# The tail of a batched mixture-of-experts attention: rank 1's transposes and every second value product through the scores' banks, the rank sums on VectorE

### What is the reference?

```python
def expert_step(acc, params):
    qw, qb_, kw, kb_, vw, vb_, ow, ob_, g = params
    q = (x @ qw.T + qb_).reshape(B, S, H, Dh).transpose(0, 2, 1, 3)
    k = (x @ kw.T + kb_).reshape(B, S, H, Dh).transpose(0, 2, 1, 3)
    v = (x @ vw.T + vb_).reshape(B, S, H, Dh).transpose(0, 2, 1, 3)
    scores = jnp.einsum('bhqd,bhkd->bhqk', q, k) * scale
    p = jax.nn.softmax(scores, axis=-1)
    o = jnp.einsum('bhqk,bhkd->bhqd', p, v)
    o = o.transpose(0, 2, 1, 3).reshape(B, S, E) @ ow.T + ob_
    return (acc + o * g[..., None], None)
```

### Which lines change?

It touches only what is issued for the last cycle and after it. Rank 1's transposes of groups 125 to 127 go to `ps_s[0]` instead of `ps_t`. The values of groups 125 and 127 go to the two halves of `ps_s[1]` instead of `ps_v`. VectorE, not GpSimd, sums the ranks of groups 123 to 126, each right after a mask. TensorE's order is regrouped: both ranks' transposes one after the other, then a projection, then values; the values of 126 and 127 stand together, with two projections behind them. The last cycle projects two pairs instead of three, and the third comes after the transposes of group 125.

```diff
@@ -299,12 +299,8 @@
                 cycle(B - 2, p, B - 1, None, None)
             for p in range(PAIRS):
                 cycle(B - 1, p, None, None, None)
-            summed(LAST - 4, PAIRS - 5, B - 1)
             scaled(LAST, PAIRS - 1, 0)
-            summed(LAST - 3, PAIRS - 4, B - 1)
             scaled(LAST, PAIRS - 1, 1)
-            summed(LAST - 2, PAIRS - 3, B - 1)
-            summed(LAST - 1, PAIRS - 2, B - 1)
 
         @block.scalar
         def _(act):
@@ -390,11 +386,11 @@
                                bias=negmax[:, u * 4 + c:u * 4 + c + 1],
                                accum_out=den[:, u * 4 + c:u * 4 + c + 1]).then_inc(s["probs_ready"], 1)
 
-            def to_sbuf(n, p, r):
+            def to_sbuf(n, p, r, src=ps_tt):
 
                 act.wait_ge(s["pT_ps"], 2 * n + r + 1)
                 dst = probT[2 * (p % 2) + r][:, :].rearrange("p (i o q) -> p o i q", o=2, q=64)
-                act.activation(dst, ps_tt[:, :].rearrange("p (o i q) -> p o i q", o=2, q=64),
+                act.activation(dst, src[:, :].rearrange("p (o i q) -> p o i q", o=2, q=64),
                                ACT.Copy).then_inc(s["pT_ready"], 1)
 
             def cycle(b, p, q2, q1, q0):
@@ -469,7 +465,7 @@
                 cycle(B - 1, p, None, None, None)
             for n in (LAST - 2, LAST - 1, LAST):
                 for r in range(2):
-                    to_sbuf(n, n % PAIRS, r)
+                    to_sbuf(n, n % PAIRS, r, ps_s[0] if r == 1 else ps_tt)
 
         @block.vector
         def _(dve):
@@ -681,11 +677,11 @@
                 g4 = gate[:, bass.ds(4 * b, 4)].rearrange("p (r o t) -> p r o t", r=2, o=1).to_broadcast([128, 2, 2, 2])
                 dve.tensor_tensor(f4, f4, g4, ALU.mult).then_inc(s["fac_ready"], 1)
 
-            def masked(n, b):
+            def masked(n, b, bank=ps_v):
                 dve.wait_ge(s["pv_ps"], n + 1)
                 if not (isinstance(n, int) and n == 0):
                     dve.wait_ge(s["osum_ready"], n)
-                dve.tensor_tensor(o_m[:, :], ps_v[:, :], seq(mask, b, 2 * T), ALU.mult).then_inc(s["om_ready"], 1)
+                dve.tensor_tensor(o_m[:, :], bank[:, :], seq(mask, b, 2 * T), ALU.mult).then_inc(s["om_ready"], 1)
 
             def finished(b):
                 dve.wait_ge(s["out_ps"], b + 1)
@@ -817,12 +813,21 @@
                 cycle(B - 2, p, B - 1, None, None)
             for p in range(PAIRS):
                 cycle(B - 1, p, None, None, None)
+            def summed(n, p):
+                dve.wait_ge(s["om_ready"], n + 1)
+                dve.tensor_tensor(o_sum[:, p * T:(p + 1) * T], o_m[:, 0:T], o_m[:, T:2 * T],
+                                  ALU.add).then_inc(s["osum_ready"], 1)
+
             masked(LAST - 4, B - 1)
             factors(LAST, PAIRS - 1, B - 1)
+            summed(LAST - 4, PAIRS - 5)
             masked(LAST - 3, B - 1)
-            masked(LAST - 2, B - 1)
+            summed(LAST - 3, PAIRS - 4)
+            masked(LAST - 2, B - 1, ps_s[1][:, 0:512])
+            summed(LAST - 2, PAIRS - 3)
             masked(LAST - 1, B - 1)
-            masked(LAST, B - 1)
+            summed(LAST - 1, PAIRS - 2)
+            masked(LAST, B - 1, ps_s[1][:, 512:1024])
             finished(B - 1)
 
         @block.tensor
@@ -959,17 +964,17 @@
                 if r == 1 or exists(n - 1):
                     pe.wait_ge(s["pT_ready"], 2 * n + r)
 
-            def to_keys(n, p, r):
+            def to_keys(n, p, r, banks=ps_t):
 
                 for i in range(8):
                     h, c, j = i // 4, i // 2 % 2, i % 2
                     for o in HALVES:
-                        last = pe.transpose(ps_t[o // 64][:, i * 64:(i + 1) * 64],
+                        last = pe.transpose(banks[o // 64][:, i * 64:(i + 1) * 64],
                                             prob[2 * (p % 4) + r][o:o + 64, h * 512 + j * T + c * 128:h * 512 + j * T + (c + 1) * 128],
                                             ident[o:o + 64, o:o + 64])
                 last.then_inc(s["pT_ps"], 1)
 
-            def values(n, p, v_done):
+            def values(n, p, v_done, bank=ps_v):
 
                 pe.wait_ge(s["v_ready"], v_done)
                 for r in range(2):
@@ -978,7 +983,7 @@
                         if r == 1 and c == 1 and exists(n + 4):
                             keys_wait(n + 2, 0)
                         for h in range(2):
-                            last = pe.matmul(ps_v[64 * h:64 * h + 64, r * T:(r + 1) * T],
+                            last = pe.matmul(bank[64 * h:64 * h + 64, r * T:(r + 1) * T],
                                              v_m[p][:, c * 128 + 64 * h:c * 128 + 64 * h + 64],
                                              probT[2 * (p % 2) + r][:, h * 512 + c * T:h * 512 + (c + 1) * T],
                                              start=(c == 0), stop=(c == 1))
@@ -1068,7 +1073,7 @@
                 if final:
 
                     project_gates(b)
-                    project_pairs(b, range(PAIRS - 5))
+                    project_pairs(b, range(PAIRS - 6))
                 if exists(n - 4):
                     if final:
                         ps_v_emptied(n)
@@ -1131,29 +1136,37 @@
                 cycle(B - 2, p, B - 1, None, None)
             for p in range(PAIRS):
                 cycle(B - 1, p, None, None, None)
-            to_keys(LAST - 2, PAIRS - 3, 0)
+
+            rank1 = (ps_s[0][:, 0:512], ps_s[0][:, 512:1024])
+
+            def keys(n, r):
+                pe.wait_ge(s["scaled_ready"], 4 * n + 2 * r + 2)
+                if n > LAST - 2:
+                    pe.wait_ge(s["pT_ready"], 2 * (n - 1) + r + 1)
+                elif r == 0:
+                    pe.wait_ge(s["pT_ready"], 2 * (n - 1) + 2)
+                else:
+                    pe.wait_ge(s["probs_ready"], 4 * (2 * LAST + 1))
+                to_keys(n, n % PAIRS, r, rank1 if r == 1 else ps_t)
+
+            keys(LAST - 2, 0)
+            keys(LAST - 2, 1)
+            project_pairs(B - 1, range(PAIRS - 6, PAIRS - 5))
             pe.wait_ge(s["om_ready"], LAST - 3)
             values(LAST - 3, PAIRS - 4, LAST + 1)
-            keys_wait(LAST - 2, 1)
-            to_keys(LAST - 2, PAIRS - 3, 1)
+            keys(LAST - 1, 0)
+            keys(LAST - 1, 1)
             project_pairs(B - 1, range(PAIRS - 5, PAIRS - 4))
-            keys_wait(LAST - 1, 0)
-            to_keys(LAST - 1, PAIRS - 2, 0)
+            pe.wait_ge(s["probs_ready"], 4 * (2 * LAST + 2))
+            values(LAST - 2, PAIRS - 3, LAST + 1, ps_s[1][:, 0:512])
+            keys(LAST, 0)
+            keys(LAST, 1)
+            project_pairs(B - 1, range(PAIRS - 4, PAIRS - 3))
             pe.wait_ge(s["om_ready"], LAST - 2)
-            values(LAST - 2, PAIRS - 3, LAST + 1)
-            keys_wait(LAST - 1, 1)
-            to_keys(LAST - 1, PAIRS - 2, 1)
-            project_pairs(B - 1, range(PAIRS - 4, PAIRS - 3))
-            keys_wait(LAST, 0)
-            to_keys(LAST, PAIRS - 1, 0)
-            pe.wait_ge(s["om_ready"], LAST - 1)
             values(LAST - 1, PAIRS - 2, LAST + 1)
+            values(LAST, PAIRS - 1, LAST + 1, ps_s[1][:, 512:1024])
             project_pairs(B - 1, range(PAIRS - 3, PAIRS - 2))
-            keys_wait(LAST, 1)
-            to_keys(LAST, PAIRS - 1, 1)
             project_pairs(B - 1, range(PAIRS - 2, PAIRS - 1))
-            pe.wait_ge(s["om_ready"], LAST)
-            values(LAST, PAIRS - 1, LAST + 1)
 
             pe.wait_ge(s["om_ready"], LAST + 1)
             for r in range(2):
```

### What did one profiled run look like?

The page is one execution under the profiler, slowest core; times in us unless marked ns, Lnnn a source line. Parts: engine busy times, 40 slices in busy tenths (PEclk is TensorE's granted clock), DMA queues, the critical chain, the costliest instruction groups (busy, mean ns, idle before and its releaser), DMA issues.

```text
span 1031.0 us, 33697 instructions
## 1 busy us (share of the span) xinstructions
PE 954.4 (93%) x12282; PEld 713.2 (69%) x12282; DVE 862.4 (84%) x2212; ACT 835.7 (81%) x2693; POOL 674.6 (65%) x767
## 2 busy tenths in 40 slices
PE   3679999999999999999999999999999999999997
PEld 1456776776777677676777777677677767767775
DVE  6787898889888888998888889888988988887752
ACT  2478979798797979879788897979879797988974
POOL 2175667767676676667677666676767667676765
PEclk8798999999999999999999999999999999999999
DMA  6000000000000000000000000000000000000000
GB/s 202 1 2 2 3 7 0 5 0 0 5 0 5 0 0 5 0 5 0 5 0 0 5 0 5 0 5 0 0 5 0 5 2 2 7 2 7 2 7 7
DMA packets 9503, 7.94 MB, mean 8 GB/s; under 512 B 1896, under 2 KB 8176, under 8 KB 9456
## 3 DMA queue, kind: packets, MB, share of 16 engines
q1 hardware_dynamic: 9024, 7.04, 2.1%
q10 hardware_dynamic: 432, 0.26, 0.2%
HBM read 5.20 MB, written 2.10 MB: 7 GB/s over the span
## 4 chain that ended last, share of the span: by engine, by line
PE 39%; DVE 22%; issue 15%; ACT 12%; POOL 10%; DVEq 1%; DMA 0%; POOLq 0%; ACTq 0%
PE ps_s L951 12%; PE ps_mv L840 12%; POOL prob L240 8%; ACT prob L389 8%; PE ps_mv L981 7%; PE ps_t L967 7%; DVE negmax L669 4%; ACT probT L397 3%; DVE g_e L640 3%; DVE q_m L656 2%; DVE v_m L661 1%; DVE h_tok L560 1%; DVE gsum L635 1%; POOL rms L224 1%; DVE x_n L506 1%
## 5 line engine op out<-in xcount | busy, mean ns | idle before, releaser
L240 POOL TENSOR_TENSOR prob<-prob,fac 128x512 f32<-128x512 f32 x512 | 516.3, 1040 | 211.3 <-DVE fac L682 210.0
L389 ACT ACTIVATE prob<-ps_s,negmax 128x256 f32<-128x256 f32 x1024 | 480.5, 489 | 89.5 <-DVE negmax L669 89.4
L669 DVE TENSOR_REDUCE negmax<-ps_s 128x2 f32<-128x512 f32 x512 | 329.2, 681 | 42.4 <-PE ps_s L951 41.8
L397 ACT ACTIVATE probT<-ps_t 128x1024 f32<-128x1024 f32 x256 | 270.0, 1055 | 61.4 <-PE ps_t L967 61.4
L951 PE MATMUL ps_s<-k_m,q_m 64*128 64x256 f32 x2048 | 282.5, 397 | 35.4 <-DVE o_m L688 18.0
L981 PE MATMUL ps_mv<-probT,v_m 128*64 128x256 f32 x2048 | 246.7, 381 | 0.5 <-DVE v_m L661 0.3
L951 PEld LDWEIGHTS ps_s<-k_m,q_m 64*128 64x128 f32 x2048 | 179.9, 188 | 94.4 <-issue 42.3
L389 ACT ACTIVATION_READ_ACCUMULATOR prob<-ps_s,negmax 128x1 f32 x1024 | 227.3, 222 | 0.0
L981 PEld LDWEIGHTS ps_mv<-probT,v_m 128*64 128x64 f32 x2048 | 150.1, 137 | 74.1 <-issue 7.5
L967 PEld LDWEIGHTS ps_t<-ident,prob 64*128 64x128 f32 x4096 | 158.5, 139 | 42.3 <-issue 36.7
L967 PE MATMUL ps_t<-ident,prob 64*128 64x64 f32 x4096 | 179.3, 226 | 2.0 <-ACT probT L397 2.0
(11 more groups left out here) (126 smaller groups left out, 815.0 us busy)
## 6 DMA issues: line engine op xcount, KB each, us to landing
out<-xs SPq DMA_DIRECT2D x16, 128.0 KB, 1.8
xs<-in_x SPq DMA_DIRECT2D x1, 640.0 KB, 9.4
q_w<-in_qW SPq DMA_DIRECT2D x1, 512.0 KB, 5.3
k_w<-in_kW SPq DMA_DIRECT2D x1, 512.0 KB, 6.2
v_w<-in_vW SPq DMA_DIRECT2D x1, 512.0 KB, 7.0
v_b<-in_vb SPq DMA_DIRECT2D x1, 512.0 KB, 7.8
o_w<-in_oW SPq DMA_DIRECT2D x1, 512.0 KB, 8.3
w_gates<-in_W ACTq DMA_DIRECT2D x1, 256.0 KB, 3.4
```

The source lines that it names most:

```text
L240: pool.tensor_tensor(pr, pr, bc(fac[:, u * 4 + 2 * h:u * 4 + 2 * h + 2], T), ALU.mult).then_inc(s["scaled_ready"], 1)
L389: act.activation(prob[u][:, c * T:(c + 1) * T], ps_s[r][:, c * T:(c + 1) * T], ACT.Exp, bias=negmax[:, u * 4 + c:u * 4 + c + 1], accum_out ...
L397: act.activation(dst, ps_tt[:, :].rearrange("p (o i q) -> p o i q", o=2, q=64), ACT.Copy).then_inc(s["pT_ready"], 1)
L669: dve.tensor_reduce(negmax[:, u * 4 + 2 * h:u * 4 + 2 * h + 2], ps_s[r][:, h * 512:(h + 1) * 512].rearrange("p (c k) -> p c k", c=2), AX.X ...
```

### How fast was the old version?

| | us |
|---|---|
| time, median of 3 runs (lowest, highest) | 1032.42 (1032.39, 1033.94) |
| the profiled execution: its time, its span | 1032.79, 1031.0 |
| busy in the span: TensorE, VectorE, ScalarE, GpSimd | 954.4, 862.4, 835.7, 674.6 |
| TensorE busy in 900 to 1000 us | 97.70 |
| TensorE busy in 1018 to 1024 us | 4.86 |

### What did the forecast say?

The prediction took the kernel's end to be bound by a chain of hand-overs more than by work. An earlier start (1.05 us) and 15.5 us of nearly gapless issue instead of 18.4 gave 1032.42 less 3.9, 1028.5 us; range 1027.6 to 1030.2.

### Did it help?

Faster: a run takes 0.5% less time than it did.

| kernel | median us (lowest, highest) | ratio to before, 95% interval |
|---|---|---|
| before, 5 runs | 1032.66 (1032.39, 1033.94) | 1 |
| after, 5 runs | 1028.05 (1026.85, 1028.23) | 0.995 [0.9935, 0.9964] |

What follows compares the result with a forecast made beforehand.

Steps and rivals of the forecast that it cites:

- first term: Behind the last cycle: with two pairs projected there, not held by GpSimd's sum, the values of group 123 start 1.05 us earlier.
- TensorE would issue almost without a gap: From the values of group 123 to the last projection: transposes, values and projections follow nearly without waits, together 15.5 us.
- the last mask would lie under the last two projections: At the tail's end: the last mask and its signal (0.74 us) are covered by the last two projections (0.86).
- GpSimd's scaling of group 127: In the tail: no longer broken by sums, it ends near 1015.7, before TensorE wants it near 1017.
- the size of the work without gaps: TensorE's work from the values of group 123 to the last projection: 15.5 us, where it was 18.4 before.
- Six transposes: Part of TensorE's work in the tail: 0.64 us each, 3.85 in all.
- Five value products: Part of TensorE's work in the tail: values of five groups at 1.9 us each, 9.5 in all.
- The five projections: Part of TensorE's work in the tail: five pair projections at 0.43 us each, 2.15 in all.
- the prediction's own sum: At the kernel's end: the last projection starts near 1023.1 instead of 1027.05, given as 3.9 us less.
- The range: Whole kernel: 1027.6 to 1030.2 us around the forecast 1028.5, allowing for some wait left out.
- The way to the other side: Tail: sums and scaling block each other or copies slow; four hand-overs lose over 1 us each, 1033.0; slower 0.02.

### Why was the prediction right in its mechanism and short by 0.7 us?

**The main cause.** The kernel became 0.5% faster (0.995 [0.9935, 0.9964]; medians 1032.66 and 1028.05 us) because in its last 25 us TensorE hardly waits any more. The largest part of the gain, 2.93 of 4.61 us, came with a bank of their own for rank 1's transposes together with TensorE's new order: those transposes no longer wait for ScalarE's copy of rank 0's out of the one bank. They start 0.49 us (by the weight loads) to 0.55 us (by the matmuls) behind rank 0's, while ScalarE copies rank 0's (1.02 us) meanwhile; in the new order that makes one head group 3.45 us long instead of 4.44. The tail, from rank 0's transposes of group 124 to the last projection, fell from 24.02 to 19.41 us, by 4.61; TensorE's matrix unit was idle for 3.23 us of it before (1.24 for two copies, 0.97 for two sums of GpSimd, 0.79 for the last mask, the rest in small pieces) and for 0.09 after. With this bank and the new order alone the tail fell by 2.93; with the bank alone taken away from the finished change 4.27 of the 4.61 were lost and the kernel took as long as before (1.0006 [0.9997, 1.0016]). That loss is larger than the 2.93 because the new order puts the two transposes side by side, where without the bank nothing hides the copy: TensorE then stood idle for 1.21 us three times, where the old order, which hid a part of the copy under the values and a projection, had 0.62 us twice. The remaining 1.68 us came, by the traces, mostly from the second bank for the values (0.96) and from the third pair's projection, which no longer makes TensorE wait for GpSimd's sum (0.60).

The bank without the new order was not run. An estimate from the trace before: there TensorE goes on only 1.29 and 1.28 us after the start of a pair's projection (1013.96 to 1015.25, 1018.41 to 1019.69), where after the change it takes 0.38, so the bank in the old order could take away about 1.8 us of waiting.

**The path and its terms.** The prediction's first term was that TensorE waits for GpSimd's sum of the third pair, 1.05 us with the pair's projection that moves behind. With that pair moved and nothing else, the tail is 1.09 us shorter, so it was right. It said that from there on TensorE would issue almost without a gap, and it did: in the whole tail it is busy for 19.32 of 19.41 us. It said that the last mask would lie under the last two projections, and it nearly did: TensorE's weight load waited 0.16 us. From the values of 127 to the last projection it is 2.69 us in both kernels; the two projections only fill a wait that was there before. GpSimd's scaling of group 127 ended at 1016.16 and not near 1015.7, still before TensorE wanted it (1016.94). The second bank for the values is worth 1.01 us, read from a kernel with that part taken away.

**What failed was the size of the work without gaps.** The mechanism held; the term that was mis-sized is TensorE's work behind the first wait. The prediction summed 15.5 us from the values of group 123 to the last projection, with prices taken from starts in the trace before. It was 14.88 (1007.61 to 1022.49). Six transposes were priced at 0.64 (3.85). That was the price ahead of a projection; rank 0's transposes, directly followed by more of their kind, take 0.49, and rank 1's 0.65, so that the six take 3.42. Five value products were priced at 1.9 (9.5), which was the price ahead of transposes, 1.93; ahead of more values it is 1.62, and ahead of projections 1.72, so that the five took 9.13 (3 x 1.93 + 1.62 + 1.72). The five projections took 2.32 and not 2.15 (3 x 0.38, then 1.18 for two with the 0.16 of the mask). Together 0.62 us less, and most of the miss: the tail shrank by 4.61 and not by 3.9. The other 0.09 is the first term (1.09 and not 1.05) and the prediction's own sum, 3.95, cut to 3.9.

**The range was too narrow below.** The median after, 1028.05, lies between 1027.6 and 1030.2, but the ratio of the runs, 0.995 on the 1032.42 shown before, gives 1027.3, just under it. Runs of one kernel also differ by more than the 0.9 us that the range left on that side: 30 runs of the kernel before took from 1030.38 to 1034.39 us.

**The way to the other side.** The prediction feared that VectorE's sums and GpSimd's scaling would hold each other up by over 1 us at each hand-over. They do hold each other up, but in the changed kernel by 0.26 and 0.22 us on two scalings (1.30 and 1.26 instead of 1.04), which end before TensorE wants them; in two other kernels one sum took 0.5 to 0.6 us longer, and nothing waited for that either. The sums back on GpSimd cost 0.15 us in the changed kernel, and VectorE's sums alone gain 0.33 in the one before, where a single projection waits for one. So where the sums are made hardly matters, though GpSimd's stood in the chain of waits before. No copy out of the scores' banks was slower: 1.02 us as before.

### What carries over to other kernels?

When a pipeline drains, buffers that were enough in the steady state become the limit, and the buffers of the finished stages lie idle: give them to the stages that are left, and then put the work of one kind side by side. Try the two together: here the new order without rank 1's bank gained next to nothing, even with all other parts of the change (0.34 us of 24.02), and bank and order together 2.93. To price a stretch without gaps, take for each piece the step to a follower of the kind that it will have in the new order, not the one that it has in the old. An engine's share in the chain of waits does not price moving its work: ask which single wait each of its pieces ends.

### What did the runs show of the hardware?

An addition on VectorE with both operands in the on-chip memory and a multiplication on GpSimd can make each other longer. Three rows on the instructions of one source line: GpSimd's scalings in the tail of the kernel after, then two of them alone, and VectorE's sums in the kernel before with VectorE's sums alone. The three numbers are the shortest, median and longest duration in ns:

```profile
L240 POOL TENSOR_TENSOR prob<-prob,fac x10: 1036/1042/1300, 1004.7 to 1015.1; 128x512 f32<-128x512 f32 x10
```

```profile
L240 POOL TENSOR_TENSOR prob<-prob,fac x2: 1036/1146/1257, 1013.9 to 1015.1; 128x512 f32<-128x512 f32 x2
```

```profile
L818 DVE TENSOR_TENSOR o_sum<-o_m x4: 418/424/1045, 1009.6 to 1021.1; 128x256 f32<-128x256 f32 x4
```

GpSimd's scaling takes 1042 ns, but 1300 and 1257 where it starts at 1010.64 and 1013.90, just behind a sum of VectorE (1010.63 and 1013.84). VectorE's sum takes 424 ns, but 1045 where it starts at 1012.19 in the middle of a scaling, and with rank 1's bank taken away one took 953. In the two kernels that had rank 1's bank and the sums on GpSimd no scaling took longer than 1043 ns. By the Trainium skill, page "SBUF — State Buffer", section "Who interferes with whom", a VectorE instruction with two inputs in that memory contends with a GpSimd instruction that reads it, and the order of issue decides who is blocked; the durations here agree, on both sides.

The tail starts up to 3.8 us apart in the traces (1001.05 with VectorE's sums alone, 1004.84 with rank 1's bank undone), though no kernel here touches what lies before it. The first 100 us of two kernels; the columns behind the length are PE, PEld, DVE, ACT, POOL, then the granted clock. First the kernel with rank 1's bank undone, then the one with rank 1's bank alone:

```profile
0.00:100.00 100.00, 66.15 (x649) 46.74 (x650) 77.40 (x232) 55.77 (x187) 38.41 (x60) 0.85 0.16 53
```

```profile
0.00:100.00 100.00, 64.42 (x680) 45.85 (x682) 79.19 (x235) 58.51 (x198) 41.33 (x63) 0.90 0.16 53
```

With a mean granted clock of 0.85 in these 100 us the tail starts at 1004.84, with 0.90 at 1001.26, and from 100 us on the clock is 1.00 in both up to the tail. Most of the 3.58 us between them is there early: the first sequence's output is sent at 140.00 and at 143.02, 3.02 us apart. So for a change of a few us in one place, the distance between two events around that place tells more than the difference of two spans. What sets the clock in that stretch was not tried.
